# Local attention: TensorE's order of score groups, value groups and the turn of the normed rows

## The chip, the cores and the metric

The kernel runs on one core of a Trainium2 chip. The metric is the device time in microseconds; the median of three runs of the kernel before is 852.08 us (849.88 to 854.91).

## The reference, cut to what matters

Four layers run in sequence on 8 batches of 256 rows of 128 values: attention with 16 heads, a routed feed-forward layer, a similarity layer, and two layers of local attention with a gated feed-forward part. The change lies in the last of them. Per layer and batch, it computes

```
h = shift_token(x);  q, k, v = split(h @ wqkv)             # 8 heads of 64
q, k = l2norm, scaled, rotated (rotary_xpos)
sim = q_window . [k_previous_window, k_window]              # windows of 64 rows, masked
o = softmax(sim) @ [v_previous_window, v_window]
x = x + o @ wo
h = shift_token(x);  h = (h - mu) / sqrt(var + 1e-5) * lg + lb
a, g = split(h @ w1 + b1);  x = x + (a * gelu(g)) @ w2 + b2
```

## The kernel before

**Units and steps.** The local attention works on 16 units (2 layers of 8 batches), each of 256 rows (two tiles of 128). It is a pipeline written out by hand: every engine has a function `step(n)`, called for n = 1 to 19 (`run_steps`, L494), which lists the parts of up to five units in the order in which that engine does them. Each engine runs its list strictly in order, and waits on semaphores that the others raise. There is no other scheduler.

**Which parts touch which unit.** In step n TensorE (L1654) projects q and k of units n and n+1 (`project1`, four parts numbered 0 to 3), turns the probabilities of unit n-2 (`turn_probs1`), turns q and k of unit n-1 (`turn_qk`), and then computes the scores of unit n-1 in four groups of two heads: `scores1(n-1, a)` with a in the order 1, 0, 3, 2. Groups 1 and 3 share one pair of PSUM banks (2 and 3), groups 0 and 2 the other (0 and 1), so group 3 waits for the exponentials of group 1, and group 2 for those of group 0 (L1530). One group is four matmuls that write the mask (L1535) and 16 of 64 rows by 64 columns (L1549). `values1(n-2, half)` multiplies the turned probabilities with v in two halves of 24 matmuls (L1591, 128 rows by 64 columns). `turn_normed(n-3)` (L1616) turns the normed rows of the feed-forward part with two matmuls of 128 by 128 (L1622). `ffn_out`, `project1`, `attn_out` and `hidden` use the full 128 by 128 array too.

**A bank that the change meets.** The second half of the values writes bank 5 (`Z_BANK`, L408). The projection number 3 of unit n has written the same bank before (`QK_BANK`, L403), and VectorE's `rotate(n, 3)` reads it. So `values1(n-2, 1)` waits for the end of `rotate(n, 3)` (L1585) in steps 2 to 15:

```
freed(pe, rotated(m + 2, 3), projected_v(m + 1, 1), (f_xm, m, m - 1), projected_v(m, 1))
```

`freed` waits for the first of its uses whose unit exists.

**VectorE** (L2202) follows the scores with `neg_max(n-1, a)`: one reduction from PSUM (L2108), a drain, and a product of 128 x 4 values in SBUF (L2110) that ScalarE's exponentials need as bias. Between these stand the rotations: `rotate(m, i)` is a reduction (L2075) and two products from PSUM (L2082, L2084). `query_scales` (L2101, L2102) scales what GpSimd's `inverse_norm` has made. At the end of the list, and the start of the next, stand `normalise1` (L2118 for the groups whose product GpSimd makes, L2120 and L2122 for the others), `residual_mid` (L2136), `stats_mid` (L2156 to L2161).

**GpSimd** (L865) adds the two products of each rotation (`add_rot`, L831), computes inverse norms with a power (L841, L856), scales the keys in two instructions (`scale_keys`, L849), and normalises the probabilities of groups 1 and 3 (L862).

**ScalarE** (L1126) computes the exponentials: `expo(m, a)`, four activations (L1083), in the same order of groups, with `square(n+1, 0)` between groups 1 and 0, then copies the two value halves out (`z_out`, L1103).

Of the kernel before, what the change touches and what calls it, by code (L numbers as in the profile page):

```python
# [54 lines left out]
def build_program(nc, A, out):  # L55

    with ExitStack() as ctx:
# [341 lines left out]
        def live(m):  # L399

            return not isinstance(m, int) or 0 <= m < UNITS
# [34 lines left out]
        def turned(m, half_):  # L436
            return f_trs, m * 4 + 2 * half_ + 2, m
# [725 lines left out]
        def _(pe):  # L1163
# [302 lines left out]
            def project1(m, i):  # L1466
                if not live(m):
                    return
                if i == 0:
                    pe.wait_ge(f_wqk, m + 1)  # L1470
                    pe.wait_ge(f_hT, m + 1)
                    freed(pe, (f_h2, m - 3, m - 4), turned(m - 2, 0), projected_v(m - 3, 0), rotated(m - 1, 0))
                elif i == 1:
                    freed(pe, (f_x, m - 4 + B, m - 5), turned(m - 2, 1), turned_p(m - 3, 0, 1), rotated(m - 1, 1))
                elif i == 2:
                    freed(pe, (f_gl, m - 3, m - 4), scored(m - 2, 3), scored(m - 2, 1), rotated(m - 1, 2))
                else:
                    freed(pe, projected_v(m - 1, 1), (f_xm, m - 2, m - 3), summed(m - 3, 1), rotated(m - 1, 3))
                j, t = 1 - i // 2, i % 2
                pe.matmul(bank(QK_BANK[i]), hT[m % 3][:, t * P:(t + 1) * P], wqkv1s[m // B][:, j * INNER:(j + 1) * INNER],  # L1480
                          start=True, stop=True).then_inc(f_qk, 1)
# [36 lines left out]
            def scores1(m, a):  # L1518
                if not live(m):
                    return  # L1520
                pe.wait_ge(f_trs, m * 4 + 2 * (a // 2) + 2)
                if a == 1:
                    freed(pe, rotated(m + 1, 2), (f_gl, m - 2, m - 3), scored(m - 1, 3), rotated(m, 2))
                    freed(pe, turned(m, 0))
                elif a == 0:
                    freed(pe, turned_p(m - 1, 1, 1), (f_hg, m - 2, m - 3), scored(m - 1, 2))
                    freed(pe, (f_hT, m + 3, m + 2), turned_p(m - 1, 1, 0), (f_hg, m - 2, m - 3), scored(m - 1, 2),
                          (f_hT, m + 2, m + 1), (f_hT, m + 1, m))
                else:
                    freed(pe, scored(m, a - 2))  # L1530
                s = m % 2
                for u in range(2):
                    for h in range(2):
                        rows = slice(h * DH, (h + 1) * DH)
                        pe.matmul(bank(SCORES[a][h])[u * WIN:(u + 1) * WIN, 0:S], identb[rows, rows],  # L1535
                                  (band if u == h else band_swapped)[rows].rearrange("p t n -> p (t n)"),
                                  start=True, stop=False, skip_group_check=True)
                for t in range(TB):
                    for u in range(2):
                        for h in range(2):  # L1540
                            k = qkT1[s][h * DH:(h + 1) * DH, 1, a, :]
                            if u == 1:
                                keys, n = k.rearrange("p (u t n) -> p u t n", u=2, t=TB)[:, :, t, :], P
                            elif t == 1:
                                keys, n = k[:, WIN:3 * WIN], P
                            else:
                                keys, n = k[:, 0:WIN], WIN
                            o = u * P + t * WIN
                            mm = pe.matmul(bank(SCORES[a][h])[u * WIN:(u + 1) * WIN, t * P:t * P + n],  # L1549
                                           qkT1[s][h * DH:(h + 1) * DH, 0, a, o:o + WIN], keys, start=False, stop=True,  # L1550
                                           skip_group_check=True)
                mm.then_inc(f_s, 1)
# [20 lines left out]
            def values1(m, half_):  # L1573
                if not live(m):
                    return
                s = m % 2
                pe.wait_ge(f_pt0, m * 2 + half_ + 1)
                pe.wait_ge(f_pt1, m * 2 + half_ + 1)
                if half_ == 0:
                    pe.wait_ge(f_v[0], m + 1)  # L1580
                    pe.wait_ge(f_v[1], m + 1)
                    pe.wait_ge(f_vm[s], 32 * (m // 2 + 1))
                    freed(pe, turned(m + 1, 1), turned_p(m, 0, 0))
                else:
                    freed(pe, rotated(m + 2, 3), projected_v(m + 1, 1), (f_xm, m, m - 1), projected_v(m, 1))  # L1585
                for a in range(2):
                    for v, t, o, n in ((v1[s][:, 0, :], 0, 0, P), (vmid[s], 1, 0, WIN), (v1[s][:, 1, :], 1, WIN, WIN)):
                        for h in range(2):
                            c = a * S + t * P + o
                            d = (2 * (2 * half_ + a) + h) * DH  # L1590
                            mm = pe.matmul(bank(Z_BANK[half_])[h * DH:(h + 1) * DH, c:c + n], v[:, d:d + DH],  # L1591
                                           pt1[half_][:, a, h, t, o:o + n], start=True, stop=True, skip_group_check=True)
                mm.then_inc(f_z, 1)
# [22 lines left out]
            def turn_normed(m):  # L1616
                if not live(m):
                    return
                pe.wait_ge(f_hn, m + 1)
                freed(pe, turned(m + 2, 0), projected_v(m + 1, 0), projected_v(m, 0))  # L1620
                for t in range(TB):
                    mm = pe.transpose(bank(NORMED_BANK)[:, t * P:(t + 1) * P], hn[:, t, :], ident[:])  # L1622
                mm.then_inc(f_h2ps, 1)
# [30 lines left out]
            def step(n):  # L1654
                project1(n, 2)
                turn_probs1(n - 2, 0)
                turn_probs1(n - 2, 1)
                turn_qk(n - 1, 0)
                turn_qk(n - 1, 1)
                turn_x(n + 1)  # L1660
                project1(n, 3)
                scores1(n - 1, 1)
                turn_normed(n - 3)
                scores1(n - 1, 0)
                ffn_out(n - 4)
                project1(n + 1, 0)
                values1(n - 2, 0)
                scores1(n - 1, 3)
                values1(n - 2, 1)
                project1(n + 1, 1)  # L1670
                scores1(n - 1, 2)
                attn_out(n - 2)
                hidden(n - 3, 1)
                shift_mid(n - 2)
                project_v(n, 1)
                hidden(n - 3, 0)
                project_v(n - 1, 0)
# [23 lines left out]
        def _(dve):  # L1701
# [72 lines left out]
            def neg_max(g, s, t):  # L1774
                if t == 0:
                    dve.tensor_reduce(nb[s][:, 0:2], scores_of(s)[:, :, 0:P + 1], AX.X, ALU.max, negate=True)
                else:
                    dve.tensor_reduce(nb[s][:, 2:4], scores_of(s)[:, :, S:2 * S], AX.X, ALU.max,  # L1778
                                      negate=True).then_inc(b_nb, 1)
# [422 lines left out]
            def step(n):  # L2202
                normalise1(n - 2, 0)
                normalise1(n - 2, 3)
                residual_mid(n - 3)
                rotate(n, 1)
                stats_mid(n - 3)
                normalise1(n - 2, 2)
                gate(n - 4)
                normed_mid(n - 3)  # L2210
                probs_out(n - 2, 0)
                rotate(n, 2)
                norm_floor(n, 1)
                probs_out(n - 2, 1)
                query_scales(n - 1)
                neg_max(n - 1, 1)
                neg_max(n - 1, 0)
                rotate(n, 3)
                if n == UNITS + 3:
                    finish_apply(3)  # L2220
                residual_out(n - 4)
                norm_floor(n, 0)
                normalise1(n - 1, 1)
                neg_max(n - 1, 3)
                rotate(n + 1, 0)
                neg_max(n - 1, 2)
                if n > UNITS - 1 and n < UNITS + 3:
                    finish_apply(n - UNITS)
                for e in ENDS_AFTER.get(n, ()):
                    finish(e)  # L2230
                if n == UNITS + 3:
                    finish_apply(4)
# [67 lines left out]
```

## Time and profile before

| | |
|---|---|
| median of three runs | 852.08 us |
| the profiled execution | 850.37 us |
| its span | 848.6 us, 23784 instructions |
| PE busy | 712.9 us (84%) |
| DVE busy | 671.9 us (79%) |
| ACT busy | 582.9 us (69%) |
| POOL busy | 497.6 us (59%) |
| mean granted TensorE clock | 0.934 |

PE is TensorE's matmuls and PEld its weight loads, DVE is VectorE, ACT ScalarE, POOL GpSimd. The span goes from the first to the last instruction; the profiled execution's own time is 1.8 us above it. Busy shares are means over stages with different limits; the local attention is the last stage, and one step in its middle is where the change has to be read.

### The profile page before, as it was taken

The page shows a single profiled execution, that of the slowest core. Times are in us where ns is not written, and L with a number is a line of the kernel's source. Part 1 is how long each engine was busy: PE and PEld are TensorE (multiplying, and loading weights), DVE is VectorE, ACT ScalarE, POOL GpSimd, SP SyncE. Part 2 cuts the span into 40 slices and gives each one's busy share as a digit, 9 for nine tenths or more (in the row PEclk, how much of TensorE's full clock was granted, in tenths as well). Part 3 has the DMA queues.
Part 4 walks back from the last instruction along what each step waited for, and adds up shares of the span by engine and source line. Part 5 has one row for each costly group of instructions (what it writes and reads, how often), then busy time and mean ns, then how long its engine had stood idle before and what let it go on. Part 6 is the DMA issues. An engine that isn't in the chain of part 4 may idle for free. (4 is left out here: it accounts for less than half of the span.)

```text
span 848.6 us, 23784 instructions
## 1 busy us (share of the span) xinstructions
PE 712.9 (84%) x7870; PEld 528.3 (62%) x7870; DVE 671.9 (79%) x1987; ACT 582.9 (69%) x1750; POOL 497.6 (59%) x554
## 2 busy tenths in 40 slices
PE   5999999999989842995456567899999999999775
PEld 3666666666659832985344335676766666766564
DVE  6788888888876766553575679999999999999775
ACT  3688888888870010674243357899999999999771
POOL 4655555555552585333882387777777777777411
PEclk9999999999999965899687889999999999999998
DMA  8464444544410093332110000000000000000001
GB/s 217 147 227 170 170 165 162 180 170 170 170 63 2 26 294 127 90 114 78 47 41 3 1 1 20 14 14 19 22 15 15 14 15 14 15 14 15 14 25 33
DMA packets 64579, 66.05 MB, mean 78 GB/s; under 512 B 13787, under 2 KB 51278, under 8 KB 64334
## 3 DMA queue, kind: packets, MB, share of 16 engines
q1 hardware_dynamic: 62414, 60.36, 22.3%
q0 software_dynamic: 2048, 4.20, 1.6%
q8 instruction: 65, 1.06, 0.6%
q14 instruction: 52, 0.43, 0.2%
HBM read 17.55 MB, written 23.00 MB: 48 GB/s over the span
## 5 line engine op out<-in xcount | busy, mean ns | idle before, releaser
L714 POOL TENSOR_TENSOR scratch<-scratch 128x256 f32<-128x256 f32 (+1 forms) x128 | 105.7, 826 | 108.9 <-DVE scratch L1760 108.9
L935 ACT ACTIVATE scratch<-psum,scratch 128x256 f32<-128x256 f32 x256 | 117.6, 479 | 3.6 <-DVE scratch L1778 3.6
L1083 ACT ACTIVATE scratch<-psum,scratch 128x128 f32<-128x128 f32 x256 | 114.9, 478 | 5.1 <-DVE scratch L2110 4.8
L841 POOL TENSOR_TENSOR scratch<-scratch,mhalf 128x16 f32<-128x16 f32 x32 | 93.7, 2929 | 0.0
L831 POOL TENSOR_TENSOR big<-big 128x512 f32<-128x512 f32 x64 | 80.8, 1271 | 9.3 <-DVE big L2084 9.3
L862 POOL TENSOR_TENSOR scratch<-scratch 128x512 f32<-128x512 f32 x32 | 33.3, 1039 | 53.3 <-DVE scratch L2118 53.3
L1211 PE MATMUL psum<-scratch 128*64 128x256 f32 x480 | 62.0, 379 | 0.0
L1771 DVE TENSOR_TENSOR psum<-psum,causal 128x512 f32<-128x512 f32 x64 | 44.8, 700 | 20.4 <-PE psum L1235 20.2
L1235 PE MATMUL psum<-scratch 64*128 64x128 f32 (+1 forms) x512 | 59.2, 350 | 0.0
L1261 PE MATMUL psum<-scratch 128*64 128x256 f32 (+1 forms) x512 | 55.7, 338 | 2.2 <-DVE scratch L1766 2.2
L1083 ACT ACTIVATION_READ_ACCUMULATOR scratch<-psum,scratch 128x1 f32 x256 | 57.5, 225 | 0.0
L935 ACT ACTIVATION_READ_ACCUMULATOR scratch<-psum,scratch 128x1 f32 x256 | 54.7, 214 | 0.0
L2075 DVE TENSOR_REDUCE scratch<-big 128x8 f32<-128x512 f32 x64 | 43.2, 675 | 12.0 <-ACT big L1054 12.0
L1261 PEld LDWEIGHTS psum<-scratch 128*64 128x64 f32 x512 | 31.5, 136 | 31.8 <-ACT scratch L944 22.8
L2108 DVE TENSOR_REDUCE scratch<-psum 128x4 f32<-128x512 f32 x64 | 43.8, 685 | 6.6 <-PE psum L1549 4.6
L2082 DVE TENSOR_TENSOR big<-psum,rot 128x512 f32<-128x512 f32 x64 | 43.4, 678 | 3.9 <-POOL big L831 3.9
L1071 ACT ACTIVATE big<-psum 128x512 f32<-128x512 f32 x64 | 34.5, 596 | 13.3 <-PE psum L1514 13.0
L1778 DVE TENSOR_REDUCE scratch<-psum 128x2 f32<-128x512 f32 x64 | 43.6, 682 | 0.0
L1054 ACT ACTIVATE big<-psum 128x512 f32<-128x512 f32 x64 | 39.1, 612 | 6.6 <-PE psum L1480 6.6
L788 POOL COPY scratch<-big 128x258 f32 x47 | 19.1, 410 | 41.5 <-ACT scratch L995 41.2
L2084 DVE TENSOR_TENSOR big<-psum,rot 128x512 f32<-128x512 f32 x64 | 43.4, 678 | 0.0
L1549 PE MATMUL psum<-big 64*64 64x128 f32 (+1 forms) x1024 | 40.0, 260 | 0.0
(286 smaller groups left out, 2125.5 us busy)
## 6 DMA issues: line engine op xcount, KB each, us to landing
routed_in<-zfill SPq DMA_DIRECT2D x64, 256.0 KB, 2.1
scratch<-w_qkv SPq DMA_DIRECT2D x60, 193.0 KB, 2.2
scratch<-xT SPq DMA_DIRECT2D x60, 128.0 KB, 2.1
big<-big SPq DMA_DIRECT2D x32, 128.0 KB, 2.3
scratch<-routed_in SPq DMA_DIRECT2D x47, 64.0 KB, 1.8
routed_out<-scratch SPq DMA_DIRECT2D x23, 128.0 KB, 1.9
big<-in_L_ffn_W SPq DMA_DIRECT2D x1, 2048.0 KB, 8.9
stream<-in_L_attn_resid_pre SPq DMA_DIRECT2D x4, 256.0 KB, 3.6
```

What stands on the lines that cost most here:

```text
L714: pool.tensor_tensor(y, y, rs[s][:, t, :].unsqueeze(2).to_broadcast([P, 2, n]), ALU.mult).then_inc(b_p, 1)
L831: pool.tensor_tensor(qk[m % 2][t][:, j * INNER:(j + 1) * INNER], t1[i % 2], t2[i % 2], ALU.add).then_inc(f_add, 1)
L841: pool.tensor_tensor(o, ss[:, :, j * H1:(j + 1) * H1], half, ALU.pow).then_inc((f_rq, f_rk)[j], 1)
L935: last = act.activation(pr[s][:, t, h, :], scores_of(s)[:, h, t * S:(t + 1) * S], ACT.Exp, bias=nb[s][:, 2 * t + h:2 * t + h + 1], accum_o ...
L1083: last = act.activation(p1[a][:, h, t, :], bank(SCORES[a][h])[:, t * P:(t + 1) * P], ACT.Exp, bias=nb1[a][:, h, t:t + 1], scale=rq8[m % 2] ...
L1211: mm = pe.matmul(bank(6)[h * DH:(h + 1) * DH, j * S:(j + 1) * S], w[:, o:o + DH], x, start=True, stop=True, skip_group_check=True)
L1235: mm = pe.matmul(scores_of(s)[:, h, t * S:t * S + (t + 1) * P], qT[s][h * DH:(h + 1) * DH, t * P:(t + 1) * P], kT[s][h * DH:(h + 1) * DH, ...
L1261: mm = pe.matmul(bank(7)[h * 64:(h + 1) * 64, S + kt * P:2 * S], vS[r][:, kt, h * 64:(h + 1) * 64], pt[:, h, 2 * kt:kt + TB, :].rearrange( ...
L1771: dve.tensor_tensor(diagonal, diagonal, mask, ALU.mult)
L1778: dve.tensor_reduce(nb[s][:, 2:4], scores_of(s)[:, :, S:2 * S], AX.X, ALU.max, negate=True).then_inc(b_nb, 1)
L2082: dve.tensor_tensor(o1, src, ca, ALU.mult)
L2108: dve.tensor_reduce(mx1[a][:], scores_both(a).rearrange("p h (t n) -> p h t n", t=TB), AX.X, ALU.max)
```

## The change

On TensorE three things move within `step(n)`: the turn of the normed rows goes ahead of the first score group, so that groups 1 and 0 stand side by side; the second half of the values goes ahead of score group 3, so that both halves stand side by side; and score group 2 goes ahead of `project1(n+1, 1)`, so that groups 3 and 2 stand side by side. On VectorE `neg_max(n-1, 2)` goes ahead of `rotate(n+1, 0)`. No instruction is added or removed, and the lists of ScalarE, GpSimd and the DMA queue are as before.

```
                 project1(n, 3)
+                turn_normed(n - 3)
                 scores1(n - 1, 1)
-                turn_normed(n - 3)
                 scores1(n - 1, 0)
                 ffn_out(n - 4)
                 project1(n + 1, 0)
                 values1(n - 2, 0)
+                values1(n - 2, 1)
                 scores1(n - 1, 3)
-                values1(n - 2, 1)
+                scores1(n - 1, 2)
                 project1(n + 1, 1)
-                scores1(n - 1, 2)
                 attn_out(n - 2)
...
                 neg_max(n - 1, 3)
+                neg_max(n - 1, 2)
                 rotate(n + 1, 0)
-                neg_max(n - 1, 2)
```

## Rows read from the trace of the kernel before

**Rows 1.** Busy time of each engine in a stretch of 20 us, with columns.

```profile
core 0: us, PE busy (x) PEld busy (x) DVE busy (x) ACT busy (x) POOL busy (x), PEclk, DMA share, GB/s
...
640.00:660.00 20.00, 19.40 (x250) 13.67 (x250) 19.08 (x49) 18.89 (x54) 15.04 (x12) 1.00 0.07 16
```

**Rows 2.** Timeline of DVE, step 9 (last row step 14): start us, length us.

```profile
654.96 0.33 DVE L2171 TENSOR_SCALAR scratch<-psum,mv,rstd 128x64 f32<-128x64 f32 x1
...
658.48 1.24 DVE L2101 TENSOR_SCALAR scratch<-scratch 128x16 f32<-128x16 f32 x1
...
662.67 0.68 DVE L2084 TENSOR_TENSOR big<-psum,rot 128x512 f32<-128x512 f32 x1
...
664.18 0.69 DVE L2108 TENSOR_REDUCE scratch<-psum 128x4 f32<-128x512 f32 x1
...
666.95 0.69 DVE L2108 TENSOR_REDUCE scratch<-psum 128x4 f32<-128x512 f32 x1
667.72 0.89 DVE L2110 TENSOR_TENSOR scratch<-scratch 128x4 f32<-128x4 f32 x1
668.54 0.16 DVE L2120 RECIPROCAL scratch<-scratch 128x4 f32<-128x4 f32 x1
...
669.78 0.68 DVE L2075 TENSOR_REDUCE scratch<-big 128x8 f32<-128x512 f32 x1
...
671.57 0.22 DVE L2156 BATCH_NORM_STATS2 st<-scratch 128x6 f32<-128x64 f32 x1
...
760.81 1.24 DVE L2101 TENSOR_SCALAR scratch<-scratch 128x16 f32<-128x16 f32 x1
```

**Rows 3.** Timeline of POOL in the same step.

```profile
657.17 2.50 POOL L831 TENSOR_TENSOR big<-big 128x512 f32<-128x512 f32 x2
...
665.12 1.27 POOL L831 TENSOR_TENSOR big<-big 128x512 f32<-128x512 f32 x1
666.55 2.04 POOL L849 TENSOR_TENSOR big<-big,scratch 128x512 f32<-128x512 f32 x2 [0.16 <-issue]
...
672.85 0.71 POOL L856 TENSOR_TENSOR rstd<-ve,mhalf 128x2 f32<-128x2 f32 x1 [2.18 <-DVE ve L2161]
```

**Rows 4.** Who waited for whom, 560 to 800 us: total us, times, longest.

```profile
POOL rstd L856 <- DVE ve L2161: 25.8, 12, 2.5
```

**Rows 5.** Timeline of PE, same step; in brackets idle us before, and its end.

```profile
655.43 1.22 PE L1514 MATMUL psum<-ident,big 64*128 64x64 f32 x32 [0.25 <-DVE scratch L2171]
...
663.38 0.27 PE L1535 MATMUL psum<-band,identb 64*64 64x256 bf16 x1 [0.35 <-ACT scratch L1083]
...
663.49 0.63 PE L1549 MATMUL psum<-big 64*64 64x64 f32 x16
664.05 1.12 PE L1591 MATMUL psum<-scratch,big 128*64 128x128 f32 x24
665.11 1.12 PE L1480 MATMUL psum<-w_qkv,scratch 128*128 128x512 f32 x2
```

**Rows 6.** Timeline of PEld: the first weight load of score group 0.

```profile
658.85 0.10 PEld L1535 LDWEIGHTS psum<-band,identb 64*64 64x64 bf16 x1 [0.17 <-issue]
```

**Rows 7.** Timeline of ACT: the end of group 0's exponentials, and the next square.

```profile
665.25 0.24 ACT L1083 ACTIVATION_READ_ACCUMULATOR scratch<-psum,scratch 128x1 f32 x1
...
668.04 0.67 ACT L1054 ACTIVATE big<-psum 128x512 f32<-128x512 f32 x1
```

**Rows 8.** Timeline of POOL and DVE in step 7, the one step that differs.

```profile
625.94 2.05 POOL L849 TENSOR_TENSOR big<-big,scratch 128x512 f32<-128x512 f32 x2 [0.47 <-issue]
...
626.81 0.20 DVE L2110 TENSOR_TENSOR scratch<-scratch 128x4 f32<-128x4 f32 x1
...
627.17 1.37 DVE L2122 TENSOR_TENSOR scratch<-scratch 128x512 f32<-128x512 f32 x1
```

**Rows 9.** Timeline of POOL and DVE in step 15.

```profile
789.66 2.04 POOL L849 TENSOR_TENSOR big<-big,scratch 128x512 f32<-128x512 f32 x2 [0.16 <-issue]
789.79 0.93 DVE L2110 TENSOR_TENSOR scratch<-scratch 128x4 f32<-128x4 f32 x1
```

More of the change, by code:

```diff
@@ L1661, in step @@
                 project1(n, 3)
+                turn_normed(n - 3)
                 scores1(n - 1, 1)
-                turn_normed(n - 3)
                 scores1(n - 1, 0)
@@ L1667, in step @@
                 values1(n - 2, 0)
+                values1(n - 2, 1)
                 scores1(n - 1, 3)
-                values1(n - 2, 1)
+                scores1(n - 1, 2)
                 project1(n + 1, 1)
-                scores1(n - 1, 2)
                 attn_out(n - 2)
@@ L2224, in step @@
                 neg_max(n - 1, 3)
+                neg_max(n - 1, 2)
                 rotate(n + 1, 0)
-                neg_max(n - 1, 2)
                 if n > UNITS - 1 and n < UNITS + 3:
```

## The prediction

> **What bounds the kernel now.** I began with the busy time of the engines in a stretch from the middle of the local attention. Three engines are nearly full there: in 20 us PE is busy 19.40, DVE 19.08, ACT 18.89, POOL only 15.04, and TensorE's granted clock is 1.00 [rows 1]. A share of busy time doesn't say which of the three sets the pace, so I read the timeline of one step on each engine. I count a step from `query_scales` (L2101): that of step 9 starts at 658.48 and that of step 14 at 760.81, so five steps take 102.33 us and one takes 20.47 [rows 2].
>
> On DVE nothing in this stretch waits for another engine by semaphore except by hundredths: the last instruction of `rotate(9, 3)` runs 662.67 to 663.35, `residual_out`, `norm_floor` and a reciprocal follow, and then the reduction of score group 3 starts at 664.18, right behind the end of that group on PE at 663.49 + 0.63 = 664.12 [rows 2, 5]. What DVE loses, it loses inside instructions. The product of group 2 (L2110) takes 0.89 us from 667.72 and ends at 668.61, and POOL's `scale_keys` runs until 666.55 + 2.04 = 668.59; `query_scales` takes 1.24 us from 658.48 and ends at 659.72, and POOL's `add_rot` runs until 657.17 + 2.50 = 659.67 [rows 2, 3]. A small DVE product in SBUF thus stands still while POOL works there.
>
> POOL for its part works towards `query_scales` from one DVE instruction on: L856 waits for `stats_mid`'s last one (L2161) in all of the 12 steps in the list of waits [rows 4]. So the loop is: DVE from `query_scales` to `stats_mid`, then POOL (L856, `add_rot`, the power L841, twice `add_rot`), which DVE's `query_scales` has to wait out. PE and ACT are not in it: PE stands idle 0.25 us for DVE ahead of `turn_qk`, and 0.35 us ahead of score group 3 for the exponentials of group 1 [rows 5]. So whatever makes DVE's stretch from `rotate(n, 3)` to `stats_mid` longer, makes every step longer.
>
> **The normed rows ahead of the scores.** This puts two matmuls of 128 x 128 ahead of groups 1 and 0, whose reductions on DVE come only after `query_scales`, which ends at 659.72, while group 0 has long begun at 658.85 [rows 2, 6]. Cost nothing; the cover is `query_scales`' own stall. It is gone in steps 16 to 19, where DVE waits for PE; bounds there together: 0.7 us less to 0.3 us more. I take 0.
>
> **Fewer changes of form on PE.** Before, ten neighbours in the list differ in the shape of tile (128 x 128, 128 x 64, 64 x 64), afterwards five. At such a place the weight loads pause 0.17 us [rows 6]. Five times that is 0.85 us of PE's time per step at most, nothing at least, since the matmuls may cover it. On the path it is worth nothing: PE isn't in the loop, and it will wait somewhere else.
>
> **The values side by side.** This is the costly part. Score group 3 now stands behind the second half of the values, and that half waits for the end of `rotate(n, 3)` on DVE, because both use bank 5. In steps 2 to 15 this is so.
> - Rotation ends at 663.35. From a DVE end to PE's next start takes 0.14 (654.96 + 0.33 = 655.29, then 655.43) [rows 2, 5]: the values start at 663.49. They took 665.11 - 664.05 = 1.06 up to the next group [rows 5]: score group 3 starts at 664.55.
> - It needs 0.74 from its first matmul to its last end (663.38 to 664.12), and DVE starts 0.06 later [rows 2, 5]: its reduction starts at 665.35 and not at 664.18. DVE stands idle for 1.17 us, with the values and the scores queued behind its own rotation.
> - Its product is asked for 0.77 later (666.95 to 667.72), at 666.12, while POOL's `add_rot` runs until 666.39 [rows 2, 3]. It ends at 666.42, the next instruction starts 0.07 before that, as 668.54 does before 668.61.
>
> **Score group 2 ahead of the projection, its reduction ahead of the rotation.** Group 2 waits for the exponentials of group 0, which end at 665.49 [rows 7]. With 0.14 + 0.74 + 0.06 its reduction can start at 666.43; DVE is ready at 666.35. So the two meet, and group 2 adds no wait to speak of. Its product is asked for at 667.20, in the first of the two instructions of `scale_keys` (666.55 to about 667.57, half of 2.04) [rows 3]. Step 7 shows what then happens: `scale_keys` ran from 625.94, so its first half ended at about 626.97, and the product asked for at 626.81 ended at 627.01, although the second half followed at once [rows 8]. So the product gets in between the two and ends at 667.60, and the rotation starts at 667.53. This rotation, 1.79 us up to the next instruction (669.78 to 671.57), now covers POOL's second half, where the product itself stood before [rows 2]. The reciprocal of the next step's list starts at 669.32. It was at 668.54. **The step gets 0.78 us longer**: 1.17 of idle time, with 0.39 given back mostly by the shorter stall. In step 7 the stall moved to L2122 (1.37 us from 627.17) and it ended at 628.54, so nothing was won [rows 8]; in the new order that instruction comes at 669.6, after `scale_keys` is over.
>
> Bounds: if the product of group 2 had no stall at all, the difference would be 667.20 + 0.09 + 1.79 - 668.54 = 0.54; if it missed the gap and had to wait for the second half, 0.78 + 1.02 = 1.80. I take 0.78, because step 7 shows the same pair of instructions.
>
> `project1(n+1, 1)` then starts at about 666.3 (665.49 + 0.14 + 0.67, as 663.38 to 664.05) and ends 1.12 later, at 667.4; ACT's square for it stood at 668.04, so it still comes in time [rows 5, 7]. `attn_out` behind it starts some 0.4 later, while the DVE instruction that needs it comes 0.78 later. No queue of DMAs is passed, and nothing on POOL moves.
>
> **The sum.** Steps 2 to 14 pay in full: 13 x 0.78 = 10.1 us. In step 15 `rotate(16, 0)` doesn't exist; group 2's product is then asked for at 789.79 and is stalled till 790.72 by `scale_keys`, whose first half ends near 790.68 [rows 9]. A reduction of group 3 that starts 1.2 us later still leaves the product before that end: 0. Step 1 has no values: 0, bounds 0.5 us either way. The profiled execution took 850.37 us (span 848.6), so it becomes 860.5. The median of the runs is 1.7 above the profiled one, and on its scale I forecast 862.2.
>
> **The rivals.**
> - *TensorE sets the pace (faster).* Place: the five changes of form and the wait of 0.35 us ahead of group 3. If PE were the bound, each of the 14 steps from 2 to 15 would lose 0.85 us: 11.9 us, 840 on the median's scale. For it: 19.40 of 20 us busy [rows 1]. It decides from the point where PE has no idle time left that another engine ends. Against it: PE's two waits for DVE and ACT in the very step [rows 5], and that DVE stops only inside instructions, for POOL. 0.06. The Trainium skill, "TensorEngine Tiling (Array Packing)", Key Properties, says that a change of tiling mode, not just of the tile, drains TensorE. By that rule the new order is the better one, and the 0.17 us pauses agree with it; whether the saved drains reach the end of the step is another matter.
> - *The late start is absorbed (no change).* `query_scales` stands still for 1.19 us (658.48 to 659.67) [rows 2, 3], more than the 0.78 that DVE is late. If POOL came to it by a clock of its own, the stall would shrink and the step stay at 20.47: 852. Against it: L856 waits for DVE each time [rows 4], so POOL comes just as much later. 0.08.
> - *The product misses the gap (slower still).* 1.80 a step, 13 steps: 23.4 us, 875.5. It decides if the second half of `scale_keys` shuts DVE out without a break, as for the 0.89 us at 667.72, which however had been asked for in the second half itself. Against it is step 7 [rows 8]. 0.06.
>
> **How the numbers follow.** The forecast has 0.80, and the sum is made at TensorE's granted clock of 1.00, which a PE less busy need not lose: it waits some 0.3 us more in 21. A measurement of this kernel can tell about 0.5%, 4.3 us, from no change. With its lower bound (0.54 x 13 = 7.0, so 859), the 0.7 of the last steps, the 0.5 of the first and the 2.2 us by which the lowest run lies below the median, the forecast alone reaches down to about 855. Upwards I allow half of the steps to miss the gap (6.6 us) and 2.8 us for the highest run: 871. The range is 855 to 871; the other three cases are outside of it. Faster 0.06, the same 0.08, slower 0.86.
>
> **What would show it.** Right: from one L2101 to the next 21.2 us; DVE's reduction of group 3 idle for some 1.2 us before it, ended by PE's L1549; PE idle ahead of the second half of the values, ended by DVE's L2084; group 2's L2110 at some 0.4 us; L2101 still at 1.24. Wrong: steps of 20.47 us with a shorter L2101 (absorbed), steps under 20 us with no wait on PE (TensorE the bound), or L2110 at 1.4 us (gap missed).

## The result, and the profile after

The kernel before has a median of 851.41 us over six runs beside the changed one, the changed kernel one of 861.62 (858.67 to 862.86). The ratio is 1.0115, with a 95% interval of 1.0097 to 1.0134: slower by 1.2%. The profiled execution took 862.61 us, with a span of 860.6, 12.0 more than before. From the `query_scales` of step 2 to that of step 15 the stretch grew from 265.97 to 276.84 us, by 10.9. Of the rest, 0.9 lies ahead of step 1, where nothing was changed, and 0.4 behind the `query_scales` of step 15; step 1 took 0.2 less.

The busy time in a stretch from the middle, with columns as in [rows 1]:

```profile
680.00:700.00 20.00, 18.57 (x249) 13.48 (x248) 17.99 (x44) 18.11 (x51) 15.52 (x11) 1.00 0.07 16
```

PE and DVE are both less full, at the same granted clock of 1.00. Timeline of DVE in step 9, as in [rows 2]:

```profile
665.37 1.23 DVE L2101 TENSOR_SCALAR scratch<-scratch 128x16 f32<-128x16 f32 x1
...
669.55 0.68 DVE L2084 TENSOR_TENSOR big<-psum,rot 128x512 f32<-128x512 f32 x1
...
670.76 0.17 DVE L2118 RECIPROCAL scratch<-scratch 128x4 f32<-128x4 f32 x1
672.23 0.69 DVE L2108 TENSOR_REDUCE scratch<-psum 128x4 f32<-128x512 f32 x1 [1.30 <-PE psum L1549]
672.99 0.30 DVE L2110 TENSOR_TENSOR scratch<-scratch 128x4 f32<-128x4 f32 x1
673.23 0.69 DVE L2108 TENSOR_REDUCE scratch<-psum 128x4 f32<-128x512 f32 x1
673.99 0.50 DVE L2110 TENSOR_TENSOR scratch<-scratch 128x4 f32<-128x4 f32 x1
674.41 0.67 DVE L2075 TENSOR_REDUCE scratch<-big 128x8 f32<-128x512 f32 x1
...
676.21 0.16 DVE L2120 RECIPROCAL scratch<-scratch 128x4 f32<-128x4 f32 x1
...
771.60 1.23 DVE L2101 TENSOR_SCALAR scratch<-scratch 128x16 f32<-128x16 f32 x1
```

Timeline of PE in the same step, as in [rows 5]:

```profile
668.62 1.12 PE L1591 MATMUL psum<-scratch,big 128*64 128x128 f32 x24
670.38 1.12 PE L1591 MATMUL psum<-scratch,big 128*64 128x128 f32 x24 [0.64 <-DVE big L2084]
671.43 0.29 PE L1535 MATMUL psum<-band,identb 64*64 64x256 bf16 x1
...
671.57 0.61 PE L1549 MATMUL psum<-big 64*64 64x64 f32 x16
672.44 0.27 PE L1535 MATMUL psum<-band,identb 64*64 64x256 bf16 x1 [0.26 <-ACT scratch L1083]
```

Timeline of POOL in the same step, as in [rows 3]:

```profile
672.00 1.27 POOL L831 TENSOR_TENSOR big<-big 128x512 f32<-128x512 f32 x1
673.43 2.04 POOL L849 TENSOR_TENSOR big<-big,scratch 128x512 f32<-128x512 f32 x2 [0.16 <-issue]
```

Below, T is the end of `rotate(9, 3)` at 670.23. The second half of the values starts at T + 0.15, after an idle time that DVE's L2084 ends. The reduction of group 3 starts at T + 2.00 after 1.30 us of idle time that PE's L1549 ends; before it was T + 0.83, after 0.14 us of idle time. Group 2 waits 0.26 us for group 0's exponentials and is done just in time. Its product is asked for at 673.99 and ends at 674.49, by the end of the first half of `scale_keys` (673.43 + 1.02 = 674.45). From L2101 to the reciprocal L2120 it is 10.84 us, and it was 10.06: 0.78 more. Five steps take 106.23 us, so one takes 21.25.

### The profile page after: what moved, and what is told of

It is laid out like the page before. It is cut to its first block, busy times and chain, and to the rows that moved or that the text cites. A ratio compares the mean times of both kernels' runs of the same rounds, so it can differ in the third digit from the quotient of the medians.

```text
span 860.6 us, 23784 instructions
## 1 busy us (share of the span) xinstructions
PE 710.4 (83%) x7870; PEld 530.4 (62%) x7870; DVE 666.9 (77%) x1987; ACT 581.5 (68%) x1750; POOL 497.7 (58%) x554
## 4 chain that ended last, share of the span: by engine, by line
PE 38%; DVE 32%; issue 9%; POOL 7%; DVEq 7%; DMA 2%; ACT 2%; SPq 2%; POOLq 0%; ACTq 0%
PE psum L1235 7%; PE psum L1211 6%; PE psum L1261 6%; PE psum L1248 4%; POOL big L804 4%; PE psum L1225 3%; DVE big L2084 3%; DVE scratch L2075 3%; DVE big L2082 3%; DVE scratch L2108 3%; DVE scratch L2110 2%; PE psum L1591 2%; DVE scratch L2101 2%; DMA scratch<-routed_in 2%; DVEq L2109 2%
## 5 line engine op out<-in xcount | busy, mean ns | idle before, releaser
L841 POOL TENSOR_TENSOR scratch<-scratch,mhalf 128x16 f32<-128x16 f32 x32 | 93.7, 2928 | 0.0
L1083 ACT ACTIVATION_READ_ACCUMULATOR scratch<-psum,scratch 128x1 f32 x256 | 55.2, 216 | 0.0
L935 ACT ACTIVATION_READ_ACCUMULATOR scratch<-psum,scratch 128x1 f32 x256 | 54.6, 213 | 0.0
L2082 DVE TENSOR_TENSOR big<-psum,rot 128x512 f32<-128x512 f32 x64 | 43.4, 678 | 3.9 <-POOL big L831 3.9
L1591 PEld LDWEIGHTS psum<-scratch,big 128*64 128x64 f32 x768 | 31.7, 137 | 23.7 <-issue 23.4
L1591 PE MATMUL psum<-scratch,big 128*64 128x64 f32 (+1 forms) x768 | 35.5, 242 | 12.0 <-DVE big L2084 12.0
L2084 DVE TENSOR_TENSOR big<-psum,rot 128x512 f32<-128x512 f32 x64 | 43.3, 677 | 0.0
L1071 ACT ACTIVATE big<-psum 128x512 f32<-128x512 f32 x64 | 34.5, 596 | 13.0 <-PE psum L1514 12.6
```

What stands on the lines that cost most here:

```text
L841: pool.tensor_tensor(o, ss[:, :, j * H1:(j + 1) * H1], half, ALU.pow).then_inc((f_rq, f_rk)[j], 1)
L935: last = act.activation(pr[s][:, t, h, :], scores_of(s)[:, h, t * S:(t + 1) * S], ACT.Exp, bias=nb[s][:, 2 * t + h:2 * t + h + 1], accum_o ...
L1083: last = act.activation(p1[a][:, h, t, :], bank(SCORES[a][h])[:, t * P:(t + 1) * P], ACT.Exp, bias=nb1[a][:, h, t:t + 1], scale=rq8[m % 2] ...
L2082: dve.tensor_tensor(o1, src, ca, ALU.mult)
L2084: dve.tensor_tensor(halves(o2), halves(src)[:, :, ::-1, :], halves(cb), ALU.mult).then_inc(f_rot, 1)
```

## The experiments

The kernels below the changed one in the table ran in three groups, each beside its own runs of the kernel before. The step is a tenth of the time from the `query_scales` of step 4 to that of step 14, taken from one profiled execution each; the ratio is that of the timed runs.

| kernel | step, us | ratio to before | 95% interval |
|---|---|---|---|
| before | 20.47 | 1 | |
| changed | 21.28 | 1.0115 | 1.0097 to 1.0134 |
| turn_only | 20.45 | 0.9961 | 0.9940 to 0.9983 |
| values_only | 20.88 | 1.0058 | 1.0030 to 1.0087 |
| max_only | 21.27 | 1.0117 | 1.0079 to 1.0156 |
| pe_part | 20.89 | 1.0059 | 1.0033 to 1.0085 |
| pe_less | 20.46 | 0.9985 | 0.9964 to 1.0007 |
| dve_less | 20.20 | 0.9976 | 0.9950 to 1.0003 |
| pool_early | 20.29 | 0.9979 | 0.9954 to 1.0003 |
| turn_pool_early | 20.20 | 0.9937 | 0.9913 to 0.9960 |
| after_pool_early | 21.49 | 1.0121 | 1.0089 to 1.0152 |
| keys_early | 19.90 | 0.9869 | 0.9823 to 0.9915 |
| after_keys_early | 20.90 | 1.0068 | 1.0043 to 1.0093 |
| control | 20.47 | 1.0011 | 0.9979 to 1.0043 |

The steps are the sharper measure: 20.47 came out again in the control. Ratios carry an error of 0.2 to 0.5%, which is 2 to 4 us.

**Which engine sets the pace: work taken from PE, and work taken from DVE.**

```
 # pe_less, in hidden
                 for c, (o, w) in enumerate(FCH):
+                    if c == 1: continue
                     mm = pe.matmul(hidden_bank(half_, c), ...
```

> The kernel before without the matmul of the second chunk (128 of 341 columns) in both halves of hidden, so that this chunk of the hidden layer is stale: about 0.5 us of TensorE's work less in each of 16 steps. Theory: not in the loop, no change within 1 us. Rival (TensorE sets the pace): 7 to 8 us faster.

```
 # dve_less, in rotate
-                dve.tensor_tensor(halves(o2), halves(src)[:, :, ::-1, :], halves(cb), ALU.mult).then_inc(f_rot, 1)
+                k = H1 // 2 if i == 1 else H1
+                dve.tensor_tensor(halves(o2)[:, 0:k], halves(src)[:, 0:k, ::-1, :], halves(cb)[:, 0:k], ALU.mult).then_inc(f_rot, 1)
```

> The kernel before with the second product (L2084) of rotate(n, 1) over four of the eight heads, so that half of this product is stale: about 0.27 us of DVE's work less in each step, between the scores and stats_mid. Theory (the loop of DVE and POOL sets the pace): 0.27 us a step, 4 us faster. Rival (TensorE sets the pace): no change.

pe_less takes more off PE than was expected: the second of the two `hidden` groups of a step takes 0.86 us up to the next instruction (677.28 to 678.14) and not 1.30 (671.32 to 672.62 in the kernel before), and there are two such groups, so some 0.9 us a step are gone. The step stayed at 20.46. 0.27 us less on DVE took 0.27 off it. In the list of waits from 560 to 780 us (total us, times, longest), PE's weight loads waited in the kernel before:

```profile
PEld psum L1480 <- ACT scratch L1123: 2.8, 11, 0.3
PEld psum L1612 <- DVE scratch L2136: 1.8, 11, 0.2
```

In pe_less, where L2137 is the L2136 of the kernel before, they wait for the same releasers longer:

```profile
PEld psum L1480 <- ACT scratch L1123: 7.0, 10, 0.8
PEld psum L1612 <- DVE scratch L2137: 6.4, 11, 0.6
```

These two waits alone grew by 8.8 us in about 10.7 steps, 0.8 us a step: what was taken off PE came back as idle time. So the 19.40 of 20 us of PE were no bound. Both kernels leave work out and compute wrong values; they show times only. In the total dve_less shows 0.24%, with an interval that touches 1; the step's 0.27 would be 0.4%, inside of it.

**The parts of the change, one at a time.**

```
 # turn_only: step on PE
+                turn_normed(n - 3)
                 scores1(n - 1, 1)
-                turn_normed(n - 3)
```

> The kernel before with one part of the change: the turn of the normed rows ahead of score group 1. Theory (the loop of DVE and POOL sets the pace, PE has idle time): two changes of tile form are gone from each step, score group 0 starts 0.2 to 0.3 us earlier, and the step stays at 20.47 us; total unchanged within 1 us. Rival (TensorE sets the pace): two pauses of 0.17 us fewer in each of some 15 steps, 5 us faster.

The step stayed, as the theory said, but the kernel got 0.4% faster, which it did not say. The gain lies in the last five steps: from the `query_scales` of step 15 to the end it took 67.04 us before and takes 64.61 (see control, below, for what of it is the part's doing).

```
 # values_only: step on PE
+                values1(n - 2, 1)
                 scores1(n - 1, 3)
-                values1(n - 2, 1)
```

> The kernel before with one part of the change: the second half of the values ahead of score group 3; group 2 and its reduction where they were. Theory: the values wait for the end of rotate(n, 3), so the reduction of group 3 starts 1.17 us later and its product ends with POOL's add_rot; the rotation follows, and the product of group 2 is asked for only after scale_keys, so it has no stall. The step gets 0.5 us longer (20.98), 13 steps: 6.6 us slower. Rival (TensorE sets the pace): two changes of form less and no wait for the exponentials, 5 to 9 us faster. Rival (this part alone is the whole cost of the change): 10 us slower.

```
 # max_only: step on PE, and on DVE
+                scores1(n - 1, 2)
                 project1(n + 1, 1)
-                scores1(n - 1, 2)
...
+                neg_max(n - 1, 2)
                 rotate(n + 1, 0)
-                neg_max(n - 1, 2)
```

> The kernel before with the other part of the change: group 2 ahead of project1(n+1, 1) and its reduction ahead of the rotation; the second half of the values stays behind group 3. The document's theory taken literally (the values are the costly part) says: nearly nothing. The timeline worked through says otherwise: group 2 waits for the exponentials of group 0, which end 1.2 us after group 3's product, so DVE stands idle about 1.3 us, group 2's product is asked for at the same moment as in the whole change and ends in the same gap of scale_keys: 0.78 us a step, 10 us slower, as much as the whole change.

Timeline of DVE in values_only, step 9: the reduction and product of group 3, then of group 2, and the reciprocal behind.

```profile
675.03 0.69 DVE L2108 TENSOR_REDUCE scratch<-psum 128x4 f32<-128x512 f32 x1 [1.30 <-PE psum L1549]
675.80 0.31 DVE L2110 TENSOR_TENSOR scratch<-scratch 128x4 f32<-128x4 f32 x1
...
678.57 0.16 DVE L2110 TENSOR_TENSOR scratch<-scratch 128x4 f32<-128x4 f32 x1
678.65 0.17 DVE L2120 RECIPROCAL scratch<-scratch 128x4 f32<-128x4 f32 x1
```

The same in max_only:

```profile
675.06 0.69 DVE L2108 TENSOR_REDUCE scratch<-psum 128x4 f32<-128x512 f32 x1
...
677.30 0.69 DVE L2108 TENSOR_REDUCE scratch<-psum 128x4 f32<-128x512 f32 x1 [1.25 <-PE psum L1549]
678.07 0.41 DVE L2110 TENSOR_TENSOR scratch<-scratch 128x4 f32<-128x4 f32 x1
...
680.20 0.16 DVE L2120 RECIPROCAL scratch<-scratch 128x4 f32<-128x4 f32 x1
```

In values_only DVE stands idle for the late group 3, but group 2's product has no stall any more (0.16 us against 0.89 before): the step is 0.41 us longer. In max_only group 3 is on time, and DVE stands idle 1.25 us for group 2, which waits for group 0's exponentials. That alone makes the regular steps 21.25 us long, as long as the whole change does. The two idle times don't add: in the whole change DVE waits 1.30 us for group 3, and by then group 2 is ready. The theory taken literally, by which the values are the costly part, fell here.

**The change with DVE's list as before** (pe_part: all of the change's edits on PE, none on DVE).

> The changed kernel with VectorE's list as before: all three moves on TensorE, but the reduction of group 2 again behind the rotation. Theory (each of the two lists has its own wait for which DVE stands idle): as with the values alone, 20.9 us a step, since group 2 is done long before its reduction is due: 0.35 us a step less than the whole change, 4.5 us faster than it, 0.5% slower than before. Rival (group 2 ahead of the projection costs by itself): 21.25.

20.89 us, as with the values alone. With PE's moves in place first, they bring 0.42 of the 0.78 us, by the late values, and DVE's own swap the other 0.36. That is a split for this order only: max_only shows that the swap without the late values costs the whole 0.78. Each of the two parts has a wait of its own, and the longer one decides.

**The stall of `query_scales`: POOL's `add_rot` earlier.**

```
 # pool_early: step on POOL
+                add_rot(n, 0)
                 ln_rstd(n - 3)
                 for e in ENDS_AFTER.get(n - 1, ()):
                     end_rstd1(e)
-                add_rot(n, 0)
```

> The kernel before with POOL's add_rot(n, 0) ahead of ln_rstd(n-3), into the time in which POOL waits for stats_mid. Theory (loop): POOL's way from stats_mid to query_scales loses one add_rot, but the last add_rot there still waits for rotate(n, 2), so the stall of query_scales ends about 0.65 us earlier, and the step gets 0.6 us shorter if PE and ACT can follow: 8 us faster. Rival (TensorE sets the pace): no change.

A miss in size: 20.29, not the 19.87 that 0.6 us less would give. Timeline of DVE in step 9:

```profile
662.20 0.64 DVE L2101 TENSOR_SCALAR scratch<-scratch 128x16 f32<-128x16 f32 x1
...
667.90 0.69 DVE L2108 TENSOR_REDUCE scratch<-psum 128x4 f32<-128x512 f32 x1 [0.72 <-PE psum L1549]
668.67 0.87 DVE L2110 TENSOR_TENSOR scratch<-scratch 128x4 f32<-128x4 f32 x1
```

`query_scales` has 0.6 us less of stall (0.64 against 1.24), and then DVE waits 0.72 us for score group 3. From L2101 to this reduction it is 5.70 us (662.20 to 667.90), exactly as in the kernel before (658.48 to 664.18): between the two the shorter stall won nothing. The reason stands in the trace of the kernel before. There DVE is ready for the reduction at 664.04, at the end of this reciprocal:

```profile
663.87 0.17 DVE L2118 RECIPROCAL scratch<-scratch 128x4 f32<-128x4 f32 x1
```

The reduction starts 0.14 us later, since PE's group 3 ends only at 664.12. Group 3 waited for ACT's exponentials of group 1 (the 0.35 us at L1535 in [rows 5]). ACT works on them without a pause from here on, up to 663.24:

```profile
656.18 1.09 ACT L1071 ACTIVATE big<-psum 128x512 f32<-128x512 f32 x2 [0.37 <-PE psum L1514]
```

PE's L1514 in turn waits for DVE's L2171 (up to 655.29), behind `stats_mid`. So two paths lead from `stats_mid` to the reduction of group 3: one over POOL and the stall of `query_scales`, and one over DVE's L2171, PE's `turn_qk`, ACT and PE's group 3. Even in the kernel before the second was 0.14 us the longer one. The 0.18 us that pool_early wins lie behind that reduction: from there to L2120 it takes 4.18 us and not 4.36.

> The kernel before with the edit on POOL and the turn of the normed rows ahead of score group 1. Theory: if the edit on POOL makes the step so short that TensorE becomes the bound (19.40 of 20 us busy before), the two pauses of 0.17 us now count, up to 0.3 us a step more than without them, 4 us; if ACT or DVE is still the bound, nothing.

With the normed rows' turn ahead of the scores as well, the step is 20.20: 0.09 us more are won, the 0.3 was too much. The reduction of group 3 comes 5.62 us after L2101 where it came 5.70 without this part. The total is 0.6% below the kernel before.

> The changed kernel with the same edit on POOL. Theory: the idle time of DVE behind rotate(n, 3) is still there, the stall of query_scales is 0.65 us shorter: 8 us faster than the changed kernel, 1.00 against the kernel before. Rival (with the stall of query_scales gone, the fewer changes of form on TensorE pay off): faster than the kernel before with the same edit.

On the changed kernel the same edit made the step longer, 21.56 in the regular steps. Timeline of POOL in step 9:

```profile
676.23 2.04 POOL L849 TENSOR_TENSOR big<-big,scratch 128x512 f32<-128x512 f32 x2 [0.16 <-issue]
```

And of DVE:

```profile
675.03 0.69 DVE L2108 TENSOR_REDUCE scratch<-psum 128x4 f32<-128x512 f32 x1 [1.30 <-PE psum L1549]
...
676.70 0.69 DVE L2108 TENSOR_REDUCE scratch<-psum 128x4 f32<-128x512 f32 x1 [0.61 <-PE psum L1549]
677.47 0.82 DVE L2110 TENSOR_TENSOR scratch<-scratch 128x4 f32<-128x4 f32 x1
```

`scale_keys` comes earlier against DVE's list, so the product of group 2 is asked for at 677.47, in the second half (677.25 to 678.27), and waits for its end. The gap is missed. In step 7 of the same execution it is met. There `scale_keys` starts 0.3 us later in the step, the product is asked for 0.09 us ahead of the end of its first half (634.08 + 1.02 = 635.10), and it has no stall. This step took 20.90, 0.66 less than the others. POOL and DVE in step 7:

```profile
634.08 2.05 POOL L849 TENSOR_TENSOR big<-big,scratch 128x512 f32<-128x512 f32 x2 [0.46 <-issue]
635.01 0.17 DVE L2110 TENSOR_TENSOR scratch<-scratch 128x4 f32<-128x4 f32 x1
```

Both the theory's 8 us and the rival's gain for TensorE are refuted; the rival of the prediction that had the gap missed is what this kernel shows.

**The stalls of the small products: `scale_keys` earlier.** `scale_keys(n-1)` needs only the keys' sums and their inverse norms, and POOL stands idle ahead of `normalise1(n-2, 1)`.

```
 # keys_early: step on POOL, with pool_early's edit and turn_only's
                 inverse_norm(n - 1, 1)
+                scale_keys(n - 1)
                 normalise1(n - 2, 1)
                 add_rot(n - 1, 3)
-                scale_keys(n - 1)
```

> The kernel before with the normed rows' turn ahead of the scores, add_rot(n, 0) ahead of ln_rstd(n-3), and scale_keys ahead of normalise1(n-2, 1), in the time in which POOL waits for a reciprocal. It needs only the keys, not add_rot(n-1, 3). Theory (the stalls of DVE's small products behind POOL are on the path): the product of group 3 waits 0.3 us and not 0.9, that of group 2 none, and the step falls from 20.20 to 19.7 if TensorE and ACT can follow: 10 us faster than before, ratio 0.988. Rival (TensorE or ACT is the bound by now): 20.2 as with the first two edits alone, ratio 0.994.

19.90 us a step, where 19.7 was expected and 20.20 is the step without this last edit; with all three edits the kernel is 1.3% faster than before (interval 0.9823 to 0.9915). Timeline of POOL in step 9:

```profile
663.29 2.04 POOL L849 TENSOR_TENSOR big<-big,scratch 128x512 f32<-128x512 f32 x2 [0.16 <-issue]
665.29 1.04 POOL L862 TENSOR_TENSOR scratch<-scratch 128x512 f32<-128x512 f32 x1
```

And of DVE:

```profile
665.24 0.69 DVE L2108 TENSOR_REDUCE scratch<-psum 128x4 f32<-128x512 f32 x1 [0.72 <-PE psum L1549]
666.01 0.34 DVE L2110 TENSOR_TENSOR scratch<-scratch 128x4 f32<-128x4 f32 x1
...
668.81 0.16 DVE L2110 TENSOR_TENSOR scratch<-scratch 128x4 f32<-128x4 f32 x1
```

Both products are nearly without a stall (0.34 and 0.16 us against 0.87 and 0.16 in pool_early, 0.23 and 0.89 in the kernel before). DVE still waits 0.72 us for score group 3. keys_early is faster than both the kernel before and the changed one.

> The changed kernel with the same two edits on POOL. Theory: the reduction of group 3 still stands behind the rotation, the values and the group itself, and that of group 2 behind group 0's exponentials: about 1.2 us a step more than the same edits on the old order, 20.9, ratio 1.005. Rival (once DVE's stalls are gone TensorE sets the pace, and the fewer changes of tile form pay): as fast as or faster than the old order with the same edits.

20.90 against 19.90 for the same POOL on the old order of scores and values: here the change costs 1.0 us a step. Timeline of DVE in step 9:

```profile
671.40 0.69 DVE L2108 TENSOR_REDUCE scratch<-psum 128x4 f32<-128x512 f32 x1 [1.29 <-PE psum L1549]
672.17 1.01 DVE L2110 TENSOR_TENSOR scratch<-scratch 128x4 f32<-128x4 f32 x1
```

And of PE:

```profile
668.48 2.21 PE L1591 MATMUL psum<-scratch,big 128*64 128x128 f32 x48
```

DVE is idle 1.29 us ahead of group 3 where it was 0.72, and group 3's product, which had 0.34, stands 1.01 us behind POOL's `add_rot`, so not all stalls are gone. PE no longer waits for `rotate(9, 3)`: it runs all 48 matmuls of the values through. So group 3 is late in this kernel because the second half of the values stands ahead of it, and not because of the shared bank. A gain from fewer changes of form did not show here either.

**Control, and the last five steps.**

> The kernel before itself, once more, on the chip that runs the others: step of 20.47 us, ratio 1.000. Its last five steps tell where the 0.4% of the normed rows' part came from, which left the steps 4 to 14 as they were: if from the last steps (score group 0 and the value halves earlier where TensorE has idle time), the stretch from the query_scales of step 15 to the end is here about 0.8 us longer than the 64.6 us there; if from a lower granted clock in one profiled execution, it is 65.4 without such a dip and 67.0 with one.

The step was 20.47, and from step 15's `query_scales` to the end it took 67.07, as before (67.04), and not 64.61 as in turn_only. Timeline of ACT, POOL and DVE in step 15 of the control:

```profile
784.88 0.56 ACT L1113 ACTIVATE scratch<-psum,vec 128x256 f32<-128x256 f32 x1 [0.72 <-issue]
...
792.45 2.04 POOL L849 TENSOR_TENSOR big<-big,scratch 128x512 f32<-128x512 f32 x2 [0.16 <-issue]
...
792.57 0.94 DVE L2110 TENSOR_TENSOR scratch<-scratch 128x4 f32<-128x4 f32 x1
793.60 1.43 DVE L2192 TENSOR_TENSOR stream<-stream 128x512 f32<-128x512 f32 x1
```

The same of turn_only:

```profile
787.83 0.59 ACT L1113 ACTIVATE scratch<-psum,vec 128x256 f32<-128x256 f32 x1
...
795.81 0.30 DVE L2110 TENSOR_TENSOR scratch<-scratch 128x4 f32<-128x4 f32 x1
796.20 0.69 DVE L2192 TENSOR_TENSOR stream<-stream 128x512 f32<-128x512 f32 x1
...
796.25 2.55 POOL L849 TENSOR_TENSOR big<-big,scratch 128x512 f32<-128x512 f32 x2 [0.16 <-issue]
```

In step 15 ACT has one part less to do and stands idle 0.72 us ahead of `normed_out` (L1113), the copy of the turned rows, which PE's L1622 finished at 784.79. With the turn ahead of the scores this wait is gone, and the product of group 2 and the sum behind it (L2192) get in ahead of `scale_keys`, with 1.4 us less of stall together. The granted clock differs too: after PE stood idle 2.58 us for DVE, 11 us of the control are at a mean of 0.84, between the two levels (1.2 and 2.4 GHz), and the matching 9 us of turn_only at 1.00, the higher one. The windows of the control, with columns as in [rows 1]:

```profile
795.00:806.00 11.00, 8.18 (x80) 5.42 (x78) 7.89 (x34) 5.26 (x11) 5.59 (x4) 0.84 0.07 17
```

The windows of turn_only:

```profile
798.00:807.00 9.00, 6.85 (x81) 4.63 (x79) 7.40 (x29) 5.99 (x14) 6.39 (x5) 1.00 0.13 29
```

The two can be told apart. From L2101 to L2136 of step 15 it is 13.15 us in the control (784.38 to 797.53) and 11.48 in turn_only (788.19 to 799.67): 1.67 less. From there to the `query_scales` of the next step it is 8.38 and 7.02, and this difference goes with the clock: dve_less has the old order too, but its clock stays at 1.00 there.

```profile
788.00:812.00 24.00, 18.98 (x286) 15.16 (x280) 18.95 (x55) 19.55 (x54) 13.41 (x10) 1.00 0.06 13
```

Its two stretches take 13.14 and 7.03 us. The whole step is 20.17 us, and 20.16 to 20.17 in pe_less, values_only and max_only, which leave the turn where it was and whose clock is 1.00 there too; it is 21.53 in the control and 18.50 in turn_only. So the turn's place gives 1.67 us in step 15, and the fall of the clock in the kernel before and the control costs 1.35 more. Behind step 15 turn_only takes 0.6 us more than the control, and its clock falls there, to 0.66 from 820 to 825 us. Where such a fall comes in these last steps differs from one execution to the next, so of the 2.5 us between these two 1.67 are the part's. The total of turn_only (1.5 to 5.1 us less, by its interval) holds that.

## Why the prediction was right or wrong

- **What bounds the kernel** was right only in part. That TensorE's work doesn't, and DVE's work does, was shown: dve_less moved the step by all that it took off DVE, pe_less by nothing. That the loop is "DVE from `query_scales` to `stats_mid`, then POOL", with "PE and ACT are not in it", was wrong: the path over `turn_qk`, ACT's exponentials of group 1 and PE's group 3 is 0.14 us longer than the one through the stall of `query_scales`. The prediction saw that the reduction of group 3 starts right behind PE's end, but counted that as no wait. Taking 0.6 us off that stall gave 0.18. The forecast for the change didn't suffer, since the late values hang on `rotate(n, 3)`, which stands behind the stall in DVE's own list. No run took work off ACT (18.89 of 20 us busy), so how much the step follows ACT alone stays open.
- **The size** was right for the whole change: 0.78 us a step forecast, 0.75 to 0.80 measured in the regular steps; 862.2 us forecast, 861.62 measured. The steps 2 to 14 grew by 10.9 us, not 10.1. In step 7 `scale_keys` started 0.3 us late, as it did before, and the step took 21.56. Before, such a delay was lost in another stall; in the changed kernel group 2's product waits for `scale_keys` itself, and the delay is passed on whole. Step 2 grew by 1.21 us, but it took 20.39 and 20.83 in two executions of the kernel before, so part of that is scatter. The medians differ by 10.2 us with an interval of 8.3 to 11.4; that this comes so near to 10.1 is in part luck.
- **The step that failed** is "The values side by side. This is the costly part", with "group 2 adds no wait to speak of". The 1.17 us of idle time are as described (1.30 measured, of which 0.14 stood there before), but the values alone cost 0.42. Group 2's reduction ahead of the rotation costs 0.78 by itself. What I had missed is that its wait for group 0's exponentials stands there in any case, hidden behind group 3's lateness, and that the old place of the reduction would have given back part of that lateness: behind the rotation its product is clear of `scale_keys`.
- **The product in the gap** of `scale_keys` was right in the changed kernel: asked for in the first half and ended with it, 0.50 us and not 0.89. That it is narrow was shown by after_pool_early, where it was missed by 0.2 us in step 9 and met in step 7.
- **"The normed rows ahead of the scores: cost nothing"** held for steps 2 to 14 (20.45). Its cover is not only gone in steps 16 to 19, as I wrote; in step 15 ACT waits for the turned rows, and the part alone gives 1.67 us there. The bound of 0.7 us for the end was too small. In the changed kernel nothing of it was seen: with the late values group 2's product in step 15 ends only with the first half of `scale_keys`, the sum behind it (L2192) stands behind the second half and takes 1.44 us, and from L2101 to L2136 it is 13.15 us again.
- **The rival that TensorE sets the pace** fell. By the rule that I cited from the Trainium skill, "TensorEngine Tiling (Array Packing)", Key Properties, changes of tiling mode drain TensorE. From `project1(9, 3)` to `ffn_out`, with two of the five places fewer, PE took 2.48 us (663.75 to 666.23) where it had taken 2.66 (656.86 to 659.52). So they were worth something to PE, about 0.09 us each and not the 0.17 of a pause, but PE had the time in idle instead: 1.43 of 20 us and not 0.60, where the prediction had reckoned with some 0.3 more.
- **The rival of absorption** fell: `query_scales` still took 1.23 us. When POOL was made early, its stall did shrink by 0.6 us, but the step by 0.2: the rest went into the wait for group 3.

## What to carry to other kernels

Before like work is put side by side on one engine, ask of each piece what it waits for: a piece that moves ahead of another takes its wait along, and everything behind it inherits it. A busy share of 97% did not make TensorE the engine that sets the pace here; taking a little work off each of two engines told them apart. A stall that is plain to see in one engine's timeline can run beside another path that is just as long; ask how much of it that path leaves to win, before you count it. Two waits that cover each other have to be tested one by one, since undoing the one that is seen gives back only the difference.

## What the runs showed of the hardware

- A small DVE product in SBUF (128 x 4) that is asked for while POOL works in SBUF ends with POOL's instruction, 0.02 to 0.04 us after it (668.61 against 668.59, 674.49 against 674.45), and it gets in between two POOL instructions that follow at once (0.50 us in step 9 of the changed kernel, 0.89 when asked for in the second). It doesn't stop for POOL's power over 128 x 16 (L841, 2.9 us): L2110 took 0.16 us beside it.
- It goes the other way round too: in step 15 of turn_only DVE's sum of 128 x 512 started 0.05 us before `scale_keys`, took its 0.69 us, and `scale_keys` took 2.55 us instead of 2.04.
- DVE's products with one operand in PSUM (L2082, L2084) took 0.67 to 0.68 us whether POOL worked or not.
